# Matrix products of the identity with itself in TensorE's waits between the first cross attention and the experts

**Trace summary.** The page is one execution under the profiler, slowest core; times in us unless marked ns, Lnnn a source line. Parts: engine busy times, 40 slices in busy tenths (PEclk is TensorE's granted clock), DMA queues, the critical chain, the costliest instruction groups (busy, mean ns, idle before and its releaser), DMA issues. The chain is left out here.

```text
span 444.1 us, 8796 instructions; the slowest of 8 cores (438.2 to 444.1 us)
## 1 busy us (share of the span) xinstructions
PE 407.4 (92%) x3260; PEld 290.9 (65%) x3260; DVE 309.9 (70%) x712; ACT 261.3 (59%) x488; POOL 134.5 (30%) x192
## 2 busy tenths in 40 slices
PE   8999899999999999957999997999979998879995
PEld 8546455544555544326788877798757997648984
DVE  5467688999999995014755765677989556998444
ACT  3465677777786877934535442445557753489432
POOL 4539903213054220307000002000856101973010
PEclk9999999999999999985999998799969999999999
DMA  4313523022151510308650000000000000000000
GB/s 106 103 40 72 104 22 77 11 67 61 18 125 37 118 49 3 81 1 222 177 174 1 1 1 1 1 0 3 1 0 1 0 2 2 0 1 1 2 1 24
DMA packets 19164, 19.02 MB, mean 43 GB/s; under 512 B 11159, under 2 KB 16328, under 8 KB 19122
## 3 DMA queue, kind: packets, MB, share of 16 engines
q1 hardware_dynamic: 15362, 12.02, 10.4%
q0 software_dynamic: 3712, 6.41, 7.0%
q10 hardware_dynamic: 48, 0.03, 0.0%
HBM read 11.84 MB, written 0.79 MB: 28 GB/s over the span
## 5 line engine op out<-in xcount | busy, mean ns | idle before, releaser
L921 DVE TENSOR_REDUCE a1m_maxima<-a1m_side 128x1 f32<-128x512 f32 (+1 forms) x208 | 126.3, 666 | 18.3 <-PE a1m_side L687 17.8
L863 ACT ACTIVATE a1m_probs<-a1m_score 128x1024 f32<-128x1024 f32 (+1 forms) x104 | 105.6, 1024 | 28.2 <-PE a1m_score L750 27.9
L687 PE MATMUL a1m_side<-a_k,a_q 64*128 64x512 f32 (+1 forms) x256 | 74.3, 407 | 0.4 <-DMA a_k<-a_k_lo 0.3
L750 PE MATMUL a1m_score<-a_q,a_k 64*128 64x256 f32 (+1 forms) x416 | 73.2, 308 | 0.3 <-DVE a_k_lo L471 0.3
L781 PE MATMUL a1m_o<-a1m_probs,a_v 128*9 128x256 f32 (+1 forms) x832 | 64.4, 381 | 4.3 <-ACT a1m_probs L863 2.1
L687 PEld LDWEIGHTS a1m_side<-a_k,a_q 64*128 64x128 f32 x256 | 38.7, 184 | 41.5 <-issue 20.2
L750 PEld LDWEIGHTS a1m_score<-a_q,a_k 64*128 64x128 f32 (+1 forms) x416 | 46.6, 181 | 7.7 <-issue 6.9
L341 POOL DMA_DIRECT2D a_k<-a_k_hi x28 | 14.2, 514 | 70.5 <-ACT a1m_shift_rows L836 52.3
L2042 ACT ACTIVATE arena<-e_score,e_bias_s,e_inverse_s 128x128 f32<-128x128 f32 (+1 forms) x64 | 30.1, 489 | 6.7 <-DVE e_bias_s L2184 6.5
L1757 POOL TENSOR_TENSOR e_inverse_s<-e_norms_s,t_minus_half 128x8 f32<-128x8 f32 x16 | 26.6, 1667 | 14.6 <-DVE e_norms_s L2160 14.0
L1752 POOL TENSOR_TENSOR e_rstd_s<-e_var_s,t_minus_half 128x2 f32<-128x2 f32 x8 | 5.6, 701 | 79.7 <-DVE e_var_s L2074 79.6
(11 more groups left out here) (318 smaller groups left out, 865.6 us busy)
## 6 DMA issues: line engine op xcount, KB each, us to landing
arena<-in_L_ffn_W_dram POOLq DMA_DIRECT2D x16, 128.0 KB, 3.6
m_wqkv<-in_L_ffn_wqkv_dram SPq DMA_DIRECT2D x2, 768.0 KB
a_k<-a_k_hi SPq DMA_DIRECT2D x28, 50.0 KB
a_k<-a_k_hi POOLq DMA_DIRECT2D x28, 50.0 KB, 2.5
a_k<-a_k_lo POOLq DMA_DIRECT2D x28, 50.0 KB, 3.5
a_k<-a_k_lo SPq DMA_DIRECT2D x28, 50.0 KB
m_w<-in_L_ffn_W_dram SPq DMA_DIRECT2D x1, 1364.0 KB, 7.7
a_ctx<-in_ctx_dram SPq DMA_DIRECT2D x2, 576.0 KB
```

What stands on the lines that cost most here:

```text
L687: mm = pe.matmul(side[bank][:, j * width:(j + 1) * width], q4[b][rows, h0 // 2 + p, qt * P:(qt + 1) * P], k4[n % SLOTS][rows, p, at:at + w ...
L750: return pe.matmul(score_ps[step % 2][0:n, cols], k4[g % SLOTS][rows, p, t * P:t * P + n], q4[b][rows, h0 // 2 + p, :], start=True, stop=True)
L863: act.activation(probs[step % NPB][0:n, :], score_ps[step % 2][0:n, :], ACT.Exp, scale=float(HD1) ** -0.5).then_inc(probs_done, 1)
L921: dve.tensor_reduce(to, from_, X, ALU.max).then_inc(max_done, 1)
```

**Starting point.**

| what | value |
|---|---|
| time, median of 3 runs | 446.39 us |
| the profiled execution's own time | 445.93 us |
| its span on the slowest core (core 3) | 444.1 us |
| spans of the eight cores | 438.2 to 444.1 us |
| granted TensorE clock, core 3 / core 0, share of 2.4 GHz | 0.962 / 0.981 |
| TensorE busy, share of the span | 92% |
| VectorE / ScalarE / GpSimd busy | 70% / 59% / 30% |
| the 12 turns of the first expert weights | from 199.91 us, 2.51 us of busy time |
| TensorE idle ahead of the last group's values / unit N | 0.50 us / 0.58 us |

**Reference program.**

```python
def reference(x, ctx_768, g_xattn, g_ffn, ...):
    x = x + jnp.tanh(g_xattn[0]) * _L0_xattn_ref(_layernorm(x), ctx_768, ...)   # stage one
    x = x + jnp.tanh(g_ffn[0]) * _L0_ffn_ref(_layernorm(x), Wg, W1, W2, W3)      # stage two
    x = x + jnp.tanh(g_xattn[1]) * _L1_xattn_ref(_layernorm(x), ctx_768, ...)
    x = x + jnp.tanh(g_ffn[1]) * _L1_ffn_ref(_layernorm(x), ...)
    return x

# _L0_xattn_ref: 16 heads of 8, per item 256 queries against 1601 keys
    attn = jax.nn.softmax(scores, axis=-1)
    out = jnp.einsum('bhqk,bhkd->bhqd', attn, v)
    return out.transpose(0, 2, 1, 3).reshape(B, Sq, E) @ wo + bo

# _L0_ffn_ref: 8 experts, the two best of each token, hidden width 341
    gate_logits = jnp.einsum('bsd,ed->bse', x, Wg)
    ...
    hidden = jax.nn.silu(jnp.einsum('bsd,ehd->bseh', x, W1)) * jnp.einsum('bsd,ehd->bseh', x, W2)
    expert_out = jnp.einsum('bseh,edh->bsed', hidden, W3)
    return jnp.einsum('bsed,bse->bsd', expert_out, gating)
```

**Modification.** The products of the identity with itself are written to a PSUM bank that nobody reads before it is written again: `score_ps[0]` in stage one, `h2[1]` in stage two. In stage one, 2 stand ahead of the last unit N, 3 ahead of the last unit W with c = 0, 2 ahead of the last unit W with c = 1, and 2 at the end of the block. In stage two, 7 stand behind the 12 turns of the expert weights, and 3 ahead of the gate products. In all there are 19, of 128 rows, 128 weights and 128 columns of f32.

```diff
                 elif what == "N":
+                    if n == NGRP - 1:
+                        a.keep_warm(pe, score_ps[0], 2)
                     pe.wait_ge(o_out, n + 1)
...
                 elif what == "W" and c == 0:
+                    if n == B - 1:
+                        a.keep_warm(pe, score_ps[0], 3)
                     pe.wait_ge(o_normed, NQ * (n + 1))
...
                 else:
+                    if n == B - 1:
+                        a.keep_warm(pe, score_ps[0], 2)
                     pe.wait_ge(ocols_done, n + 1)
...
                     values(u[1])
                 else:
                     unit(u, use, bank)
+            a.keep_warm(pe, score_ps[0], 2)
...
+    def keep_warm(self, pe, times):
+
+
+        for i in range(times):
+            pe.matmul(self.h2[1][:, 0:P], self.k.ident[:], self.k.ident[:], start=True, stop=True)
+
...
             for n in range(self.FIRST_JOBS):
                 self.turn(pe, n)
+            self.keep_warm(pe, 7)
...
         def tensor(pe):
+            self.keep_warm(pe, 3)
             pe.wait_ge(k.wg_in, 16)
             pe.wait_ge(*self.emptied(2))
             pe.wait_ge(*normed)
```

**Predicted.** Bound by a chain of short TensorE, VectorE and ScalarE steps, then by TensorE alone, its clock fallen to 1.2 GHz. Terms of 0.5, 0.5, 0.8 and 2.2 us give 4.0, less 0.8: 446.4 - 3.2 = 443.2 us, range 441.3 to 446.5.

**After the run.** The edit saved 0.6% of the run time.

| | before | after |
|---|---|---|
| time, median of 17 runs each | 446.45 us | 443.35 us |
| lowest and highest run | 445.48, 448.06 us | 442.34, 447.07 us |
| ratio, with its 95% interval | | 0.994 (0.9925 to 0.9954) |
| the profiled execution's own time | 445.93 us | 443.35 us |
| spans of the eight cores in it | 438.2 to 444.1 us | 437.5 to 441.6 us |

The kernel became faster by 0.6%, 2.7 us by the ratio and 3.1 us by the medians.

The account below looks back on a forecast made before the run.

Parts of the forecast that it names:

- the fourth and largest term: Hidden products of stage two, 4.70 us at half clock: 2.2 us shorter if the clock holds.
- The end of stage one: Turns of the rows and product with wo, 0.65 + 1.19 us: 0.5 us shorter if the clock holds.
- The turns of x and the gate products: Stage two, ahead of the hidden products: turns (1.12 us) 0.5 us shorter, gate products (1.85 us) 0.8 us shorter.
- The fall at the barrier between the stages: In the almost empty 2.04 us barrier wait some cores lose the clock, regained before the hidden products; 0.8 us taken off.
- The way to a loss: Slowest core's clock low until 205 us; seven products take 3 us, delay turns of x 1.3 us; time about 447.5 us.

**Why the prediction was right, and where its steps missed.**

I forecast 443.2 us, from a sum of 4.0 us less 0.8 us for cores that would lose the clock; measured were 443.35 us. The direction, the cause and, within 0.1 us on the mean core, three of the four terms were right. That the two times lie 0.15 us apart is in part luck: the fourth and largest term was too large, the 0.8 us were taken off for a fall that cost next to nothing, and the spread of the eight cores, whose slowest sets the time, was not in the sum at all.

**The main cause is TensorE's granted clock.** Before the change all eight cores fell to 1.2 GHz between 194.5 and 197.4 us and stayed there for 13.7 to 17.1 us, through the gate products and the first hidden products. With the nineteen products of the identity three cores keep 2.4 GHz there and five lose it for 3.4 us. The stretch from the last value products of stage one to the first down products of the experts fell from 26.67 to 24.23 us in the mean of the cores. With the same nineteen products cut to 8 columns the clock fell as before, that stretch took 27.64 us and the kernel 447.56 us. So the same instructions in the same places, with TensorE as busy in the records, do not pay when the clock falls.

The terms that follow are means over the eight cores.

**The end of stage one (turns of the rows, product with wo): 0.5 us forecast, 0.4 us measured.** The turns of the normalised x started 10.55 us into the stretch before and 10.11 us after. The gain is uneven: 0.5 to 0.9 us on the four cores that had lost the clock by the start of the product with wo, 0.2 us at most on the four that lost it later.

**The turns of x and the gate products: 0.5 and 0.8 us forecast, 0.5 and 0.8 us measured.** From the turns of x to the gate products it took 1.88 us and now 1.41, from there to the first hidden product 1.70 and now 0.93.

**The hidden products: 2.2 us forecast, 0.7 us measured. This is the term that was mis-sized.** From the first hidden to the first down product it took 12.53 us in the mean and now 11.79. Three things went into it. First, I took 2.2 us off 4.70 us at half clock, nearly half; not all of it scales, for the way to the start of the tenth product went from 4.63 us on core 3 of before to 2.71 us on core 4 after, which is 1.9 us. Second, a faster TensorE runs into VectorE, which works through the second pick of the gating ahead of the low part of the next weights; TensorE waits 0.71 us for it, and from the tenth product to the first down product core 4 needs 8.92 us where core 3 of before needed 8.08. When VectorE's second pick and the weighing were put one unit later, the wait fell to 0.2 us, the stretch on cores that kept the clock from 24.0 us to between 23.5 and 23.8 us, and the kernel took 443.56 us. Third, three cores lose the clock at 204.4 to 205.6 us, just ahead of the first hidden product, and need 24.6 us for the stretch instead of 24.0. I had looked for the fall at the barrier only.

**The fall at the barrier between the stages, for which I took off 0.8 us, costs next to nothing.** Two cores lose the clock at 198.4 and 198.6 us. The turns of weights and the seven products keep TensorE busy, the clock is back after 3.4 us, before it is needed, and these cores cross in 23.96 and 23.99 us, like those that do not lose it there.

**The way to a loss (the products overrun the wait at half clock) is real but small.** With the ten products of stage two alone the clock was low when they came; seven took 2.88 us and delayed the turns of x by 0.7 us. In return the clock was back for the gate and hidden products, and the stretch was still 1.9 us shorter than before. Only with 8 columns, where the clock did not come back before the hidden products, did the overrun go with a slower kernel. By its own terms this way gave 446.4 + 1.3 = 447.7 us, where I wrote about 447.5.

So the terms measured give 0.4 + 0.5 + 0.8 + 0.7 = 2.4 us on the mean core. The sum of the forecast was read from core 3, the slowest of before, and there they are 0.7 + 0.5 + 0.8 + 1.3 = 3.3 us: its stretch went from 27.27 to 23.96 us, that of cores 5 and 6 from 27.27 to 23.99 and 24.02 us. On that core the hidden products were put 0.9 us too high, which the 0.8 us taken off happened to make good.

The mean span over all executions fell by 2.0 us (441.6 to 439.6), the median time by 3.1 us. The difference has to do with the metric, the slowest of eight cores, which the prediction left out. Before, 65 of 224 spans of single cores were above 443 us, after the change 2 of 136. Either half of the change leaves that tail in part (14 of 80 spans with the nine products of stage one alone, 445.77 us; 10 of 72 with the ten of stage two alone, 445.54 us), and one such core in eight is enough to set the time. On the mean core the halves add up: 0.5 and 1.5 us, and 2.0 us together. On the slowest core they do not: 0.6 and 0.3 us, and 2.4 us together. The 0.5 us of the first half are not in the stretch, which stayed at 26.68 us (26.67 before).

The tail goes with a low clock: the mean granted clock of a core was below 0.97 on 126 of 224 before and on 1 of 136 after. Two groups of falls add to it, that at the end of stage one and the later ones near 271 and 322 us. In the profiled execution of before the three cores above 443 us (3, 5 and 6) are those that had the clock low for 17.1 us from the end of stage one and for 17.1 us again between 230 and 425 us. What the later falls cost shows behind the stretch: from the first down products to the end the cores with 3.4 us of low clock in them needed 220.4 and 220.5 us, those with 17.1 us 223.7 to 223.9 us. The change leaves them (13.2 us of low clock between 230 and 425 us in the mean of the cores before, 14.1 after). After it core 4 is the slowest, although its stretch of 23.99 us is among the shortest, for it has 20.5 us of low clock behind it. Why the halves keep as much of the tail as they do is open, as these falls differ between cores and executions and no run was made to hold them.

The Trainium skill (TensorE: Matmul & The Clock Gate, in Part 1: The HAM clock gate) says that the activity monitor's window is free-running and does not start anew with the kernel. The traces agree so far as they go: the same program, on eight cores, lost its clock 2.3 to 4.8 us after the start of the last value products before the change (at 194.5 to 197.4 us), and at the barrier, at the end of the gate products or not at all in this stretch after it.

**What to carry to other kernels.**

Before pricing filler work for TensorE, mark in the trace where the clock is low and what runs there on the path: here a fall in a wait cost nothing where the clock was back before the work that needed it (23.96 against 23.99 us), and a clock kept up to the end of a stage brought the stretch nothing where it fell right behind (26.68 against 26.67 us). Put the filler directly ahead of the clock-bound work: that part carried 1.9 of the 2.4 us here. Check the granted clock and not the busy time, for filler of 8 columns looked as busy as filler of 128 and held nothing. Then check what the other engines allow once TensorE is faster. With a metric of the slowest core, look at the spread over cores and runs as well as at one core's path.

**What the runs showed of the hardware that was not expected.**

An identity product of 8 columns takes as long in the records as one of 128 (3.07 against 2.88 us for seven, both at a granted clock of 0.50 most of the time), and so looks just as busy, but nineteen of them did not keep the clock up: the kernel took 447.56 us. A product of 128 columns took 0.25 us at full clock (1.76 us for seven), not the 0.21 us that I had put down.

TensorE's turns through the identity gain from the clock as the products do: four turns of x took 0.65 us at a granted clock of 1.00 and 1.12 us at 0.50. The Trainium skill (TensorE: Matmul & The Clock Gate, Part 4: PE-mode transpose) says of transpose mode that the full clock does not engage; these f32 turns, issued as `pe.transpose`, did run at it, and the measurement decides.

Here a clock that was lost later also came back later. With the products of stage one alone five cores fell at 197.9 to 198.8 us instead of 194.5 to 197.4 us, and were low for 13.7 us all the same.
